# A four-layer network on one core: the second expert layer from a fixed list of 20 tiles, and the output stored by token groups

## What was changed

For the layer with a capacity, a list of 20 tiles is made when the program is built: the first two whole blocks of each expert (16 tiles), then four tiles that each take the last 128 slots of two experts. The tiles are written out one after another, without loops or registers, and TensorE reads the first weights from where all experts' weights lie. The table is not made for this layer. In the last layer the turning, copying and storing move into the expert stage and follow the sums group by group, the results are loaded back at most two groups at a time, and the stage `store` goes away.

```diff
-            meanwhile=None, mixed=None, scanned=None, add_after=True):
+            meanwhile=None, mixed=None, scanned=None, add_after=True, out=None):
...
+    plan = None
+    if capacity is not None:
+        whole = capacity // SLOTS * ST
+        assert capacity == whole * P + P
+        plan = [[(e, ST * b + t) for t in range(ST)] for b in range(capacity // SLOTS) for e in range(E)]
+        plan += [[(e + t, whole) for t in range(ST)] for e in range(0, E, ST)]
+        n_tiles = len(plan)
+    uses = [len(range(v, n_tiles, TURN)) for v in range(TURN)]
     for v in range(TURN):
-        core.pool_count[f"stored{v}"] += n_tiles // TURN * ST * 16
+        core.pool_count[f"stored{v}"] += uses[v] * ST * 16
...
+                def load_planned(i):
+
+                    v, (first_e, first_b) = i % TURN, plan[i][0]
+                    if plan[i][1][0] == first_e:
+                        at = (first_e * REGION * ST + first_b) // ST
+                        sp.dma_start(xbuf[v][:, :, :], rows_x[at]).then_inc(x_in[v], 16)
+                    else:
+                        for t, (e, b) in enumerate(plan[i]):
+                            sp.dma_start(xbuf[v][:, t, :], rows_x[e * REGION + b // ST, :, b % ST, :]).then_inc(x_in[v], 16)
+
+                if plan is not None:
+                    sp.wait_ge(s["scattered"], core.pool_count["scattered"])
+                    for i in range(n_tiles):
+                        if i >= TURN:
+                            sp.wait_ge(stored[i % TURN], had[f"stored{i % TURN}"] + i // TURN * ST * 16)
+                        load_planned(i)
                     for v in range(TURN):
-                        sp.wait_ge(stored[v], ST * 16 + had[f"stored{v}"])
-                        load(1, v)
-                    sp.wait_ge(s["scattered_g3"], core.pool_count["scattered_g3"])
-                with sp.Fori(2 if before_all else 1, n_turns) as k:
+                        sp.wait_ge(stored[v], had[f"stored{v}"] + uses[v] * ST * 16)
...
                 for g in range(4 if add_after else 0):
+                    if g >= 2:
+                        sp.wait_ge(b_in[g - 2], 32)
                     for k in range(2):
                         sp.dma_start(back[k][:, 8 * g:8 * g + 8, :], results[:, k, 8 * g:8 * g + 8, :]).then_inc(b_in[g], 16)
-                for v in range(AHEAD):
+                if out is not None:
+                    view = out.rearrange("b c n -> c b n")
+                    y = core.xn_cm[:, :].rearrange("c (b n) -> c b n", b=B)
+                    for g in range(4):
+                        sp.wait_ge(s["copied_out"], 2 * g + 2)
+                        sp.dma_start(view[:, 4 * g:4 * g + 4, :], y[:, 4 * g:4 * g + 4, :]).then_inc(s["stored_out"], 16)
+                    sp.wait_ge(s["stored_out"], 64)
...
+                def planned_rows(i):
+
+                    pe.wait_ge(x_in[i % TURN], sum(16 * len({e for e, _ in plan[n]}) for n in range(i % TURN, i + 1, TURN)))
+                    if i >= 2:
+                        pe.wait_ge(s["ready"], i - 1)
+                    for t in range(ST):
+                        last = pe.transpose(xT_ps[i % 2][:, t * P:(t + 1) * P], xbuf[i % TURN][:, t, 0:C], core.ident[:, :])
+                    last.then_inc(s["turned"], 1)
+
+                def planned_up(i):
+
+                    u, pieces = i % 2, plan[i]
+                    pe.wait_ge(s["ready"], i + 1)
+                    for f in range(FT):
+                        if pieces[0][0] == pieces[1][0]:
+                            last = pe.matmul(h_ps[u][:, f, :], w_all[:, pieces[0][0], f * P:(f + 1) * P], xT[u][:, :],
+                                             start=True, stop=True)
+                        else:
+                            for t in range(ST):
+                                last = pe.matmul(h_ps[u][:, f, t * P:(t + 1) * P], w_all[:, pieces[t][0], f * P:(f + 1) * P],
+                                                 xT[u][:, t * P:(t + 1) * P], start=True, stop=True)
+                        if f % 2:
+                            last.then_inc(s["h"], 1)
+
+                def planned_down(i):
+
+                    u = i % 2
+                    pe.wait_ge(s["y_read"], i + 1)
+                    pe.wait_ge(s["act"], (i + 1) * FT)
+                    for t in range(ST):
+                        for f in range(FT):
+                            at = FT * P + f * C
+                            last = pe.matmul(y_ps[u][:, t, :], hid[u][:, f, t * P:(t + 1) * P], w_all[:, plan[i][t][0], at:at + C],
+                                             start=f == 0, stop=f == FT - 1)
+                    last.then_inc(s["y"], 1)
+
+                if plan is not None:
+                    pe.wait_ge(s["routed"], 1)
+                    pe.wait_ge(s["w_all"], E * 16)
+                    for i in range(AHEAD):
+                        planned_rows(i)
+                    for i in range(n_tiles):
+                        planned_up(i)
+                        if i:
+                            planned_down(i - 1)
+                        if i + AHEAD < n_tiles:
+                            planned_rows(i + AHEAD)
+                    planned_down(n_tiles - 1)
...
+                if out is not None:
+                    for j in range(J):
+                        pe.wait_ge(s["summed"], 16 * (j // 8) + 8 + j % 8 + 1)
+                        pe.transpose(core.ps[:, j * P:(j + 1) * P], core.x_tm[:, j, :], core.ident[:, :]).then_inc(s["turned_out"], 1)
...
+                if plan is not None:
+                    for i in range(n_tiles):
+                        u, pieces = i % 2, plan[i]
                         for f in range(FT):
                             if f % 2 == 0:
-                                wait_turn(act, s["h"], (k * TURN + u) * 2 + f // 2 + 1, core.passed)
-                            act.activation(hid[u % 2][:, f, :], h_ps[u % 2][:, f, :], act_fn,
-                                           bias=of(e, B1 + f, B1 + f + 1) if bias else 0.0).then_inc(s["act"], 1)
+                                act.wait_ge(s["h"], i * 2 + f // 2 + 1)
+                            b1 = [w_all[:, e, B1 + f:B1 + f + 1] for e, _ in pieces]
+                            if pieces[0][0] == pieces[1][0]:
+                                last = act.activation(hid[u][:, f, :], h_ps[u][:, f, :], act_fn, bias=b1[0])
+                            else:
+                                for t in range(ST):
+                                    at = slice(t * P, (t + 1) * P)
+                                    last = act.activation(hid[u][:, f, at], h_ps[u][:, f, at], act_fn, bias=b1[t])
+                            last.then_inc(s["act"], 1)
...
+                if out is not None:
+                    for n in range(NB):
+                        act.wait_ge(s["turned_out"], 4 * n + 4)
+                        act.activation(core.xn_cm[:, n * BANK:(n + 1) * BANK], bank(n), ACT.Copy).then_inc(s["copied_out"], 1)
...
-                table(len(TABLES) - 1)
+                if plan is None:
+                    table(len(TABLES) - 1)
+                else:
+                    dve.sem_inc(s["routed"], 1)
...
+                def planned_columns(i):
+
+                    if i >= 2:
+                        dve.wait_ge(s["h"], 2 * i - 2)
+                    dve.wait_ge(s["turned"], i + 1)
+                    dve.tensor_copy(xT[i % 2][:, :], xT_ps[i % 2]).then_inc(s["ready"], 1)
+
                 dve.sem_inc(s["y_read"], 2)
                 dve.wait_ge(s["w_all"], E * 16)
-                start = 0
-                for u in range(AHEAD):
-                    prepare(start, u)
-                with dve.Fori(0, n_turns) as k:
-                    for u in range(TURN):
-                        prepare(k, u + AHEAD)
-                        if bias:
-                            e = expert_of(dve, k * TURN + u)
-                        dve.wait_ge(s["y"], k * TURN + u + 1)
-                        if bias:
-                            dve.tensor_tensor(ybuf[u][:, :, :], y_ps[u % 2], over(of(e, B2, B2 + C), 1, ST), ALU.add)\
-                                .then_inc(s["y_read"], 1)
-                        else:
-                            dve.tensor_copy(ybuf[u][:, :, :], y_ps[u % 2]).then_inc(s["y_read"], 1)
+                if plan is not None:
+                    for i in range(AHEAD):
+                        planned_columns(i)
+                    for i in range(n_tiles):
+                        if i + AHEAD < n_tiles:
+                            planned_columns(i + AHEAD)
+                        dve.wait_ge(s["y"], i + 1)
+                        for t in range(ST):
+                            last = dve.tensor_tensor(ybuf[i % TURN][:, t, :], y_ps[i % 2][:, t, :],
+                                                     w_all[:, plan[i][t][0], B2:B2 + C], ALU.add)
+                        last.then_inc(s["y_read"], 1)
...
+                if plan is not None:
```

(171 more changed lines are left out.)

## What the kernel has to compute

```python
def _L1_ffn_ref(x, gate_w, w1, b1, w2, b2):
    C = math.ceil(CAP_FACTOR * N / E)          # N = 4096, E = 8: 640
    xf = x.reshape(N, Dx)
    probs = jax.nn.softmax(xf @ gate_w.T, axis=-1)
    topk_vals, topk_idx = jax.lax.top_k(probs, K)
    topk_vals = topk_vals / topk_vals.sum(-1, keepdims=True)
    flat_e = topk_idx.reshape(N * K)
    onehot = jax.nn.one_hot(flat_e, E, dtype=jnp.int32)
    pos = jnp.cumsum(onehot, axis=0)[jnp.arange(N * K), flat_e] - 1
    keep = pos < C
    ...
    expert_in = buf[:, :C]
    h = jax.nn.gelu(jnp.einsum('ecd,edf->ecf', expert_in, w1) + b1[:, None, :], approximate=False)
    expert_out = jnp.einsum('ecf,efd->ecd', h, w2) + b2[:, None, :]
    gathered = expert_out[flat_e, jnp.minimum(pos_safe, C - 1)]
    w = (topk_vals.reshape(N * K) * keep).astype(x.dtype)
    out = (gathered * w[:, None]).reshape(N, K, Dx).sum(axis=1)
    ...

# the last layer: shared experts for all tokens, two routed ones for each
t = t + _L3_ffn_ref(_ln_t(t), ...)
x = _from_tokens(t, x)
return x
```

## The kernel as it stood

| | us |
|---|---|
| median of 3 runs | 2012.88 |
| lowest and highest | 2009.25, 2016.25 |
| the profiled execution's own time | 2016.96 |
| its span | 2015.2 |
| PE busy in the span | 1383.2 |
| DVE busy | 1257.0 |
| POOL busy | 946.8 |
| ACT busy | 780.9 |

### Profiler output for the unedited kernel

How to read it: one execution, slowest core, us unless ns; L and a number is a source line. 1 busy time by engine, 2 the same in 40 slices (tenths; PEclk the granted TensorE clock), 3 DMA queues, 4 the chain that set the end, 5 groups by cost and what they waited for, 6 DMA issues and landing times. The chain is left out here.

```text
span 2015.2 us, 33996 instructions
## 1 busy us (share of the span) xinstructions
PE 1383.2 (69%) x8944; PEld 1006.5 (50%) x8945; DVE 1257.0 (62%) x2846; ACT 780.9 (39%) x1818; POOL 946.8 (47%) x797
## 2 busy tenths in 40 slices
PE   4699648893383656666665329744799466999992
PEld 2488537892231111111114329733699335899992
DVE  5499873235777999999995652268333485512334
ACT  2399423341255444444442314322233134543441
POOL 1100067652100899999991664507475201733551
PEclk7599758996685676666666559955799767999996
DMA  3800213223000444434442102151222303111224
GB/s 134 334 3 1 94 41 85 80 64 93 10 10 8 114 103 102 103 102 103 104 104 97 42 22 63 48 170 51 64 86 61 99 1 124 53 48 44 67 63 125
DMA packets 131468, 157.26 MB, mean 78 GB/s; under 512 B 19658, under 2 KB 96047, under 8 KB 130784
## 3 DMA queue, kind: packets, MB, share of 16 engines
q1 hardware_dynamic: 113968, 125.57, 22.3%
q0 software_dynamic: 17408, 30.60, 4.6%
HBM read 101.30 MB, written 59.64 MB: 80 GB/s over the span
## 5 line engine op out<-in xcount | busy, mean ns | idle before, releaser
L1989 POOL DMA_INDIRECT results<-ex_y,ex_x x288 | 290.4, 1008 | 276.5 <-DVE ex_y L1951 173.2
L1982 POOL DMA_INDIRECT slots<-ex_row,ex_idx x256 | 255.4, 998 | 233.8 <-DVE ex_idx L1728 131.0
L888 PE MATMUL ps<-xn_cm,ident 64*64 64x512 f32 x1024 | 213.2, 918 | 112.7 <-POOL xn_cm L1011 112.6
L1499 PEld LDWEIGHTS ps<-ex_w_all,ex_hid 128*128 128x128 f32 x2304 | 278.5, 192 | 7.0 <-issue 0.6
L1499 PE MATMUL ps<-ex_w_all,ex_hid 128*128 x2304 | 280.7, 275 | 0.1
L1488 PE MATMUL ps<-ex_xT,ex_w 128*128 128x256 f32 x1152 | 279.1, 386 | 0.7 <-DVE ex_xT L1937 0.7
L1642 ACT ACTIVATE ex_hid<-ps,ex_w_all 128x256 f32<-128x256 f32 x416 | 174.3, 470 | 253.6 <-PE ps L1488 252.1
L924 ACT ACTIVATE ps<-ss_dt_room,ss_a 128x510 f32 (+1 forms) x256 | 166.0, 680 | 235.9 <-DVE xn_cm L962 138.6
L1488 PEld LDWEIGHTS ps<-ex_xT,ex_w 128*128 128x128 f32 x1152 | 212.5, 195 | 24.5 <-DVE ex_xT L1937 1.1
L1011 POOL TENSOR_TENSOR xn_cm<-xn_cm,xn_tm 128x1024 f32<-128x1024 f32 x64 | 150.4, 2350 | 130.1 <-DVE xn_cm L962 130.1
L1951 DVE TENSOR_TENSOR ex_y<-ps,ex_w_all 128x256 f32<-128x256 f32 x104 | 44.2, 425 | 195.4 <-PE ps L1499 195.4
(11 more groups left out here) (390 smaller groups left out, 2301.2 us busy)
## 6 DMA issues: line engine op xcount, KB each, us to landing
xn_tm<-bc SPq DMA_DIRECT2D x128, 256.0 KB, 3.5
ex_x<-slots SPq DMA_DIRECT2D x152, 129.0 KB, 2.2
slots<-fill SPq DMA_DIRECT2D x18, 924.5 KB, 16.1
ex_row<-results SPq DMA_DIRECT2D x32, 512.0 KB, 7.2
ex_w_all<-in_L_experts SPq DMA_DIRECT2D x24, 578.0 KB, 8.1
scan_b<-bc SPq DMA_DIRECT2D x32, 256.0 KB, 3.6
results<-ex_y,ex_x POOLq DMA_INDIRECT x288, 2.3
results<-fill SPq DMA_DIRECT2D x4, 1024.0 KB, 24.8
```

The lines of the kernel that those rows point to most:

```text
L888: last = pe.matmul(y_ps[h][o:o + Q, :], core.ident[r:r + Q, r:r + Q], rows[r:r + Q, h, :], start=False, stop=stop)
L1499: last = pe.matmul(y_ps[u % 2][:, t, :], hid[u % 2][:, f, t * P:(t + 1) * P], of(e, at, at + C), start=f == 0, stop=f == FT - 1)
L1982: pool.indirect_dma_start(core.slots, bass.IndirectOffsetOnAxis(ap=idx[:, k, g * GJ + j:g * GJ + j + 1], axis=0), row[k][:, g * GJ + j, :] ...
L1989: pool.indirect_dma_start(core.results, bass.IndirectOffsetOnAxis(ap=xbuf[v][:, t, C:C + 1].bitcast(I32), axis=0), ybuf[v][:, t, :], None, ...
```

## A guess before measuring

The prediction took TensorE to bound the second routed layer and summed 2012.9 - 14.9 (four tiles) - 0.5 (look-ahead tiles) - 6.0 (kernel end) = 1991.5 us, with a range of 1986 to 1998 us.

## Timing with the edit

Faster: a run takes 1.1% less time than it did.

The changed kernel takes 1990.85 us (median of 4, 1989.91 to 1992.57) against 2013.76 us for the kernel before (median of 4), a ratio of 0.989 with a 95% interval of 0.987 to 0.991. That is 22.9 us less; 1991.5 us was predicted. Measured once more, it was 1991.21 against 2013.07 us, a ratio of 0.9887 (0.9872 to 0.9902). Under the total, the layer and the end each gave more than their terms of the sum, and stages with the same code differed between the runs by as much.

The account below looks back on a forecast made before the run.

Parts of the forecast that it names:

- four tiles fewer: Second routed layer: with TensorE the bound, 20 tiles instead of 24 at 3.73 us each save 14.9 us.
- an end that follows the sums: Kernel end: turns, copies and stores follow the sums by token block, ending at 2009.2 instead of 2015.2 us, gaining 6.0 us.
- off the path: Second routed layer: loads wait for the last row write, so dropping the tile table and weight copies buys nothing.
- two look-ahead tiles: End of the second routed layer: no longer turning and copying these tiles saves about 0.5 us.
- the last store: Kernel end: after the last copy, the store takes the same 4.7 us as in the kernel before.
- the loads keep ahead of the sums: Kernel end: staged loads of the results should keep ahead of VectorE, which needs 4.44 us for a group.
- the wait at the end of the layer stays: End of the second routed layer: the wait there remains, so no gain was counted for it.
- the sign: Whole kernel: faster by over 0.3% given 0.95, within 0.3% 0.03, slower 0.02.
- The way to a slower kernel: Second routed layer: fetching straight code holds TensorE to 4.9 us a tile, 98 us instead of 90, total about 2015 us.

## Afterwards

### Why the prediction was right, and where its terms missed

The kernel went from 2013.76 to 1990.85 us, 22.9 us less, and 1991.5 us with a range of 1986 to 1998 was predicted. The causes it named, four tiles fewer and an end that follows the sums, are the ones that the runs show; one of its steps missed and one term was too small.

**The main cause is that the second routed layer computes 20 tiles instead of 24, with TensorE as the bound.** The prediction said this from a tile every 3.73 us with TensorE busy in all of every 10 us, and took 4 x 3.73 = 14.9 us for it. With 24 tiles written out in place of 20, and all else as in the changed kernel, the layer was 15.3 us longer and the time 2005.56 instead of 1990.85 us, 14.7 us more. The list of tiles alone, with the old end, took 17.3 us off. A tile still costs 3.73 us, and one that joins two experts 3.80. The change saves by dropping the empty half of each expert's third tile, not by making a tile cheaper.

**Wrong: that all else in the layer "is off the path".** The prediction reasoned that the loads wait for the last row write anyway, so that doing without the loop, the table and the weight copies brings no more than 0.5 us, at the end, for two look-ahead tiles. 24 tiles written out took 2.7 us less than the 24 of the loop (112.1 and 114.9 us from the last row write to the next stage's first load). Of these, 0.4 us lie at the end, as that term had it, and 2.3 at the start, where it had nothing. That the row write comes last was right, and the table itself wasn't on the path: VectorE had it done at 1184.6 us, and the last row write started at 1200.38. But between the row write and the full rate of tiles stands a start that the prediction didn't look at: the first load went out 2.1 instead of 3.1 us after the row write, eight loads were issued in 4.0 instead of 8.5 us, and TensorE's clock rose sooner (0.88 instead of 0.58 of full speed granted in the second 5 us), so that the third tile's products began 10.6 instead of 12.1 us after the first load (1200.18 to 1210.76, 1203.51 to 1215.62). The layer's 18.0 us then add up as 14.9 for four tiles, 2.5 at the start, 0.4 for the look-ahead tiles and 0.4 behind the last write of results, less 0.2 for the four joined tiles. Which part of the written-out form brings the earlier clock wasn't separated. In the Trainium skill, "TensorE: Matmul & The Clock Gate", Part 1, the half-rate clock is the default and activity releases it; the trace agrees, with 0.50 of full speed after 13 to 16 us of idle time, and 1.00 once the tiles run.

**Right in mechanism and too small: the end of the kernel.** The prediction let the turns, copies and stores follow the sums group by group and expected 5.9 us from the last sum to the end, against 11.9 before, a gain of 6.0 us. It became 4.5 us, a gain of 7.4. The last turn and copy took 1.16 us, as taken (1.2). The mis-sized term is the last store: 4.7 us were carried over from the kernel before, where four stores of 512 KB ran on end at 340 GB/s and the last stood in their queue; apart from each other, the last needed 3.3 us. With the store by groups alone the time fell by 6.3 us, to 2007.89. Holding the turns back until all sums were done brought the stretch to 10.8 us, and what followed the last copy to 4.3, so 6.3 us of the stretch's gain are the overlap, 1.0 of them the queue of stores, and 1.1 the stage boundary. That kernel's time was longer than the changed one's by only 3.8 and 4.4 us, in two measurements; the rest lies in parts whose code is the same in both, and why stays open. The Trainium skill, "DMA: Bandwidth & Descriptors", in "Anatomy of one DMA", splits the time of a transfer that GpSimd starts into a constant part of about 2 us, mostly completion, and bytes over the rate. Here a lone store of 512 KB, started by SyncE, landed 2.9 us after its issue, of which its bytes at 347 GB/s take 1.5, so what is left is 1.4 us, less than the page's 2.

**Right: the loads keep ahead of the sums, and the wait at the end of the layer stays.** Started two groups at a time, the loads left the sums at 17.77 us, against 17.76. From the layer's last write of results to the next stage's first load it was 12.2 us before and 11.8 after.

**Right, and that decided the sign: straight code did not slow TensorE here.** The way to a slower kernel was a tile of 4.9 us because of code fetched without a loop. Written-out tiles took 3.73 us.

**The total came out closer than its terms.** Read from their own stretches, the terms were 4.0 us too small together: 18.0 for the layer and 7.4 for the end, where the sum had 15.4 and 6.0. The profiled spans differ by 24.4 us, because in that run an earlier, unchanged part was 2.3 us quicker and the parts between were 3.4 us slower. Of those, the last layer's 2.3 us were gone in a second trace of the same kernel (312.9 us instead of 315.5). Timed, the list of tiles alone gave 17.3 us and the store by groups alone 6.3, so that in the medians the layer's term was 1.9 us short and the end's 0.3; both together gave 22.9, where the sum had 21.4. The forecast was counted from 2012.9 us, the median of three runs of the kernel before, whose median of four in the comparison is 2013.76; this difference of 0.9 us made up for part of the 1.5 us that the saving was short. That the time was met within 0.7 us is therefore partly luck.

### What to carry to other kernels

Where one engine is busy in all of a stage, count the units of work that hold only padding and multiply by the time between two of them: that product was right to 0.4 us. Add the way to the steady rate as a term of its own: how soon after the last wait the first loads go out, how far apart they are, and at which clock the first unit runs. And don't carry the time of a last transfer over from a queue of them: on its own a store of 512 KB ended the kernel 3.3 us after the last copy, in the queue 4.3 to 4.7 us.

### What the runs showed that was not expected

- Loads with addresses from registers went out 1.15 us apart (eight in 8.46 us), with addresses known beforehand 0.5 us apart (eight in 3.97 us), and the first of them 2.1 instead of 3.1 us after the last row write.
- After 13 to 16 us without work, TensorE's clock in the second 5 us of the layer's tiles was 0.58 and 0.62 of full speed in the two kernels with the loop, 0.81 to 0.88 in six traces with tiles written out, although the engine was busy for all 5.0 us each time.
- Turning last costs 6.3 us in the stretch it changes, in both traces of it, and 3.8 and 4.4 us in the medians. Stages ahead of any changed code differ by 1 to 4 us between traces (the last row write of layer 1 came between 1196.6 and 1200.4 us), so that a term of 2 us is read from its own stretch and not from the total.
